# Decay factors of the scans in a PSUM bank, and one modulation row block in SBUF

**Profiler page.** One profiled execution on the slowest core, in us unless ns is written; L12 is line 12 of the kernel. 1 busy time (PEld: TensorE's weight loads), 2 busy tenths in 40 slices (PEclk: granted clock), 3 DMA queues, 4 the chain that ended last, 5 costly groups with the idle time before them and its releaser, 6 DMA issues.

```text
span 463.3 us, 5084 instructions; the slowest of 8 cores (458.1 to 463.3 us)
## 1 busy us (share of the span) xinstructions
PE 414.6 (89%) x2038; PEld 350.6 (76%) x2038; DVE 309.3 (67%) x432; ACT 150.6 (33%) x212; POOL 100.7 (22%) x70
## 2 busy tenths in 40 slices
PE   5966999875579908999999999999999999999997
PEld 5745788775479908888888888888888888888886
DVE  3999829999576926874646364576464634873847
ACT  2454362241555621331313051404040523140400
POOL 1624527777234680000000000000000000110000
PEclk9897899977889967999999999999999999999999
DMA  7990202000400000252222222252222222162002
GB/s 130 290 330 9 90 3 91 1 1 10 173 1 1 8 23 17 91 183 91 92 91 93 91 91 92 91 181 92 91 92 91 92 91 92 59 213 92 0 1 91
DMA packets 8799, 40.03 MB, mean 86 GB/s; under 512 B 1226, under 2 KB 2118, under 8 KB 4680
## 3 DMA queue, kind: packets, MB, share of 16 engines
q1 hardware_dynamic: 7448, 30.27, 19.4%
q0 software_dynamic: 1328, 9.44, 5.8%
HBM read 38.13 MB, written 1.05 MB: 85 GB/s over the span
## 4 chain that ended last, share of the span: by engine, by line
PE 69%; DVE 17%; DMA 6%; ACT 3%; SPq 2%; issue 1%; POOL 1%; DVEq 0%; ACTq 0%
PE psum L152 21%; PE psum L153 21%; PE psum L154 21%; DMA temporal<-x 4%; PE psum L1563 3%; DVE x_prefix L1043 3%; DVE trace L1043 2%; DMA raw<-in_wg 2%; DVE last_state L1047 1%; DVE x_prefix L1029 1%; DVE trace L1029 1%; DVE trace L1053 1%; SPq L430 1%; DVE soma L875 1%; POOL w_lo L707 1%
## 5 line engine op out<-in xcount | busy, mean ns | idle before, releaser
L152 PE MATMUL psum<-a_hi,w_hi 128*128 128x512 f32 (+4 forms) x572 | 214.8, 376 | 39.5 <-DVE a_lo L1154 13.4
L153 PE MATMUL psum<-a_lo,w_hi 128*128 128x512 f32 (+4 forms) x572 | 211.9, 370 | 0.0
L154 PE MATMUL psum<-a_hi,w_lo 128*128 128x512 f32 (+4 forms) x572 | 211.3, 369 | 0.0
L152 PEld LDWEIGHTS psum<-a_hi,w_hi 128*128 128x128 f32 x572 | 113.0, 198 | 59.4 <-POOL w_lo L707 13.0
L154 PEld LDWEIGHTS psum<-a_hi,w_lo 128*128 128x128 f32 x572 | 112.7, 197 | 17.7
L153 PEld LDWEIGHTS psum<-a_lo,w_hi 128*128 128x128 f32 x572 | 113.1, 198 | 17.1
L1183 DVE SCALAR_TENSOR_TENSOR a_lo<-psum,a_hi 128x512 fp32r<-128x512 f32 x48 | 32.8, 689 | 79.9 <-ACT a_hi L686 79.9
L686 ACT ACTIVATE a_hi<-psum 128x512 fp32r<-128x512 f32 x48 | 28.3, 597 | 145.0 <-PE psum L154 144.8
L482 ACT ACTIVATE w_hi<-raw 128x2048 fp32r<-128x2048 f32 x27 | 51.6, 1909 | 14.7 <-DMA raw<-in_swi 6.4
L1188 DVE TENSOR_TENSOR w_lo<-raw,w_hi 128x2048 fp32r<-128x2048 f32 x21 | 47.9, 2281 | 0.0
L724 POOL DMA_INDIRECT raw<-in_wi,row_at x4 | 3.8, 948 | 179.1 <-DVE x_prefix L1197 179.1
(11 more groups left out here) (198 smaller groups left out, 381.4 us busy)
## 6 DMA issues: line engine op xcount, KB each, us to landing
raw<-in_swi SPq DMA_DIRECT2D x8, 1024.0 KB, 4.8
raw<-in_swo SPq DMA_DIRECT2D x8, 1024.0 KB, 4.8
raw<-in_g SPq DMA_DIRECT2D x3, 1024.0 KB, 4.8
x_prefix<-in_xp SPq DMA_DIRECT2D x4, 256.0 KB, 8.8
raw<-in_wg SPq DMA_DIRECT2D x4, 256.0 KB, 8.6
raw<-in_wg SPq DMA_DIRECT2D x1, 1024.0 KB, 13.2
x<-in_xo SPq DMA_DIRECT2D x1, 1024.0 KB, 15.0
trace<-in_xt SPq DMA_DIRECT2D x1, 1024.0 KB, 13.9
```

What stands on the lines that cost most here:

```text
L152: pe.matmul(out, w_hi, x_hi, start=start, stop=False)
L153: pe.matmul(out, w_hi, x_lo, start=False, stop=False)
L154: return pe.matmul(out, w_lo, x_hi, start=False, stop=stop)
```

**Starting point.**

| | before |
|---|---|
| three runs | 465.26, 465.59, 473.81 us |
| median | 465.59 us |
| the profiled execution | 465.5 us, span of its slowest core 463.3 us |
| spans of the 8 cores | 458.1 to 463.3 us |
| busy: PE, DVE, ACT, POOL | 414.6, 309.3, 150.6, 100.7 us |
| DVE scans at line 1043 | 8 with mean 1605 ns, 8 with mean 1511 ns |
| chain that ended last | PE 69%, DVE 17%, DMA 6%, ACT 3%, POOL 1% |

**Reference program.**

```python
def causal_ema(b, tau_raw):
    alpha = exp(-softplus(tau_raw))
    h[t] = alpha * h[t-1] + b[t]            # over t, for every batch and feature
    return h

ctx    = causal_ema(x, tau_ctx)             # x: 4 x 1024 x 512
wg     = sigmoid(concat[x, ctx] @ Wg.T + bg)
gated  = x * wg
h1     = gelu(x @ Wn1.T + bn1)
mod    = 0.5 + sigmoid(h1 @ Wn2.T + bn2)    # D = 4 modulations per token
traces = [causal_ema(gated * mod[..., d], tau_raws[d]) for d in range(4)]
temporal = sum_d traces[d] * softmax(blend, 0)[d]
gate   = sigmoid(temporal @ Wtemp.T + btemp)
soma   = gelu(x @ Wsoma.T + bsoma)
x = x + layernorm((soma * gate) @ Wout.T) * gamma + beta
# then a selected linear layer, a reaction-diffusion step and three MLPs
...
```

**Patch.** The decay factors, computed once into the SBUF tile `alpha`, are copied into the first columns of PSUM bank 7, and the scans take their decay from there, spread over the 512 tokens. The fourth modulation lay in that bank until now: ScalarE's addition of 0.5 writes it to a row buffer in SBUF instead (a part of the tile `misc`), and does so first of the four. The context's decay is copied once near the start, all five after the fourth modulation has left the bank; TensorE waits for the context scans before it writes the bank.

```diff
@@ -114,6 +114,7 @@
 PRE_BANK = (1, 2, 3, 4)
 MOD_PRE_BANK, CARRY_BANK = 5, 4
 MOD_BANK = (0, 5, 6, 7)
+DECAY_BANK = MOD_BANK[D - 1]
 WG_BANK = (1, 2, 3)
 
 
@@ -214,6 +215,7 @@
     wn1 = misc[:, 1, 0:NT]
     h1 = misc[:, 1, 0:NT]
     std, rstd = misc[:, 0, :], misc[:, 1, :]
+    last_mod = misc[:, 0, 0:NT]
 
     bg_hi, bg_parts, ones_rows = co_lo[0:2, 0, 0:E], co_hi[0:2, 0, 0:E], co_hi[0:2, 1, 0:P]
     head_in = (x_prefix[:, 0, 0:512], x_prefix[:, 3, 0:512])
@@ -243,6 +245,7 @@
     total, inverse, share = sb("total", [P, 1]), sb("inverse", [P, 1]), sb("share", [P, MLPS])
     is_first, is_second = col("is_first"), col("is_second")
     psum = ctx.enter_context(nc.psum_tensor("psum", [P, 8, 512], F32))
+    decay = psum[:, DECAY_BANK, 0:1 + D]
 
 
     small_loaded, labels_loaded = sem("small_loaded"), sem("labels_loaded")
@@ -540,9 +543,10 @@
             act.wait_ge(mod_group, n + 1)
             act_chain(act.activation(psum[:, MOD_BANK[n], :], psum[:, MOD_BANK[n], :], ACT.Sigmoid, bias=col("bn2", n)))
         act_settled()
-        for n in range(D):
-            act.activation(psum[:, MOD_BANK[n], :], psum[:, MOD_BANK[n], :], ACT.Identity, bias=half[:, 0:1])\
-               .then_inc(mod_done, 1)
+        act.wait_ge(bg_split, 1)
+        for n in reversed(range(D)):
+            act.activation(last_mod[:, :] if n == D - 1 else psum[:, MOD_BANK[n], :], psum[:, MOD_BANK[n], :], ACT.Identity,
+                           bias=half[:, 0:1]).then_inc(mod_done, 1)
         sigmoid_wg(0)
         weight_hi(TEMP)
 
@@ -860,6 +864,8 @@
         settled()
         chain(dve.reciprocal(alpha[:, :], alpha_tmp[:, :]))
         settled()
+        chain(dve.tensor_copy(decay[:, 0:1], alpha[:, 0:1]))
+        settled()
 
         def extra_tokens():
             dve.tensor_copy(x[:, :, HEAD0:HEAD1 + 1], x_prefix[:, :, 0:2])
@@ -872,7 +878,7 @@
 
 
         def context(dst, src, k, start):
-            return dve.tensor_tensor_scan(dst, alpha[:, 0:1].to_broadcast([P, NT]), src, start, ALU.mult, ALU.add)
+            return dve.tensor_tensor_scan(dst, decay[:, 0:1].to_broadcast([P, NT]), src, start, ALU.mult, ALU.add)
 
         for k in range(K):
             dve.wait_ge(xp_loaded[k], 16)
@@ -1019,14 +1025,17 @@
             dve.wait_ge(t_hi_done, k + 1)
             dve.tensor_tensor(t_lo[:, k, OWN], temporal[:, k, OWN], f(t_hi[:, k, OWN]), ALU.subtract).then_inc(t_lo_done, 1)
 
+        dve.wait_ge(mod_done, 1)
+        chain(dve.tensor_copy(decay, alpha[:, :]))
         dve.wait_ge(mod_done, D)
+        settled()
         for k in range(K):
             tr, g = trace[k % 2], gated[:, k % 2, :]
             dve.wait_ge(gated_done, k + 1)
             if k >= 2:
                 dve.wait_ge(temporal_done, k - 1)
             for n in range(D):
-                ins = dve.scalar_tensor_tensor(out=tr[:, n, 0:NT], in0=psum[:, MOD_BANK[n], :], scalar=blend_w[:, n, k:k + 1],
+                ins = dve.scalar_tensor_tensor(out=tr[:, n, 0:NT], in0=psum[:, MOD_BANK[n], :] if n < D - 1 else last_mod[:, :], scalar=blend_w[:, n, k:k + 1],
                                                in1=g, op0=ALU.mult, op1=ALU.mult)
                 if n < D - 1:
                     chain(ins)
@@ -1040,7 +1049,7 @@
                     dve.wait_ge(step, steps[0] - (D - 2) + n)
                 else:
                     dve.wait_ge(gated_used, k + 1)
-                ins = dve.tensor_tensor_scan(tr[:, n, 0:NT], alpha[:, 1 + n:2 + n].to_broadcast([P, NT]), tr[:, n, 0:NT],
+                ins = dve.tensor_tensor_scan(tr[:, n, 0:NT], decay[:, 1 + n:2 + n].to_broadcast([P, NT]), tr[:, n, 0:NT],
                                              start_state[:, k, n:n + 1], ALU.mult, ALU.add)
                 ins.then_inc(scanned, 1)
             dve.wait_ge(scanned, (k + 1) * D)
@@ -1393,6 +1402,7 @@
 
         pe.wait_ge(h1_lo_done, 2)
         pe.wait_ge(mod_pre_in, 1)
+        pe.wait_ge(co_done, K)
         for n in range(D):
             three_passes(pe, psum[:, MOD_BANK[n], :], wn2_hi[:, cols_of(n)], wn2_lo[:, cols_of(n)], h1_hi[1], h1_lo[1],
                          True, True).then_inc(mod_group, 1)
```

**After the run.** Run time went down by 1.4%.

The changed kernel took 458.87 us (median of four runs, 458.5 to 459.85), a ratio to the kernel before of 0.9862, 95% interval [0.9835, 0.989]: about 6.4 us less. In the profiled executions the span of the slowest core went from 463.3 us (core 2) to 457.7 us (core 6). Some executions of these kernels took much longer (473.81, 476.69 and 503.51 us, the last two with a granted clock down to 0.87 and 0.79 on one die against about 0.95 on the other); the ratios leave such executions out, the medians keep them.

The account below looks back on a forecast made before the run. VectorE was taken to bound 68 to 122 us, TensorE the rest. Middle chunks 1.6, last chunk 2, first chunk's scans 1.6, less 1.0 and 0.7, made 3.5 us, taken as 2.8: 462.8 us, between 460.3 and 465.7.

Parts of the forecast that it names:

- A scan with its decay in PSUM behaves like the multiplications with a PSUM input: Trace scans on VectorE: 1.25 us always instead of up to 2.24 us, with GpSimd not held up either.
- 0.8 us for each of the middle chunks: Second and third chunk: four scans go from about 6.0 to 5.0 us, taken as 0.8 us gain each.
- 0.7 us off the sum for small copies that go on losing to GpSimd: Deduction for small copies still losing to GpSimd: the net 3.5 us is taken as 2.8 us.
- The last chunk gives about 2 us: Last chunk: GpSimd's addition falls from 2.15 to about 1.1 us and a second scan is freed; about 2 us gain.
- The fourth multiplication costs 1.0 us in the first chunk: First chunk: reading only SBUF, it waits for GpSimd's 4.61 us subtraction, pushing 0.7 and 0.35 us of work behind it.
- 0.7 us in the others together: Other chunks: each fourth multiplication may meet a GpSimd operation; a cost of 0.7 us for all.
- Nothing comes from the context scans at the start: Near the kernel's start: the context scans wait for loads, so no gain comes from them.
- The rest is only shifted: Outside the VectorE stretch: TensorE bounds the rest, which is only shifted in time.

**Why the prediction had the main wait right and its sum too small.**

The main cause of the gain of 6.4 us (458.87 us, ratio 0.9862 [0.9835, 0.989]) is that the scans of the traces, with their decay in PSUM, no longer shut GpSimd out and are no longer shut out by it. With everything else of the change kept and all scans reading their decay from SBUF again, the kernel took 466.18 us; with only the context's scans doing so, 458.9 us. So 7.3 us hang on where the traces' scans find their decay. In the same comparison the kernel before took 464.35 us and the whole change 458.58 us: the room in PSUM is paid for with 1.8 us, the fourth modulation in SBUF. And with GpSimd's products and additions cut from 512 to 4 tokens, SBUF and PSUM decays gave 27.4 and 27.5 us from first to last scan, where the full kernels have 34.1 and 28.9 us.

Point by point:

- **A scan with its decay in PSUM behaves like the multiplications with a PSUM input, 1.25 us always.** Right. The longest of the 16 took 1283 ns, where 2248 ns were seen before. The page "SBUF — State Buffer" of the Trainium skill, section "Who interferes with whom", says that a VectorE instruction with at most one SBUF input, outside the two-port modes, does not contend with GpSimd, and that one with two SBUF inputs contends with a GpSimd instruction that reads SBUF. The traces agree: before the change four multiplications with a PSUM input took 2.73 us together beside a subtraction of 4.61 us on GpSimd; after it the one that now reads only SBUF took 3.56 us and ended about half a microsecond behind that subtraction.
- **0.8 us for each of the middle chunks, and 0.7 us off the sum for small copies that go on losing to GpSimd.** This is the step that failed, and most of it lies in the copies. From one chunk's first scan to the next one's it was 10.27, 10.04 and 10.03 us before and 8.44, 8.52 and 8.40 us after, 1.5 to 1.8 us each, 5.0 us in all. The four scans gave 1.0 us (5.79 to 4.80; in the first chunk 1.8, 6.60 to 4.81). The copy of four elements behind them gave another 0.6 us in each of these three chunks, 1.9 us in all, where the prediction had 0.7 us of loss: it took 1.07 us before and 0.41 to 0.46 us after. It still waits for GpSimd's second addition and ends with it, but GpSimd, no longer held up, had begun that addition 0.9 us sooner against the scans (1.7 us in the first chunk), and was nearly done with it when the copy came.
- **The last chunk gives about 2 us.** Nearly right: 14.5 us to 12.7 us from the last scan to the last low part of the traces. The last scan went from 2.22 to 1.25 us, and the copy's wait behind the long subtraction from 4.33 to 3.49 us, as GpSimd's addition in front of that subtraction fell from 2.15 to 1.26 us. The wait of 5.02 us that followed stayed 5.04.
- **The fourth multiplication costs 1.0 us in the first chunk and 0.7 us in the others together.** Too small in the first chunk: 1.9 us. About half of it is the wait for the long subtraction. The other half was not foreseen: the small operations behind it now run into GpSimd's next gate product, and one of 16 elements took 1.09 us instead of 0.17. But 0.8 us of that came back at once, as the first chunk's scans no longer met this product: with their decay still in SBUF they took 5.81 us instead of 6.60. With the SBUF multiplication put first of the four, the head of the stage was 7.4 us instead of 9.05, but the chunks behind lost 1.4 us and the kernel took 458.28 us, no different from the change. In the other chunks the estimate was right: from the first multiplication to the first scan it was 2.64 us in each before, and 3.22, 2.74 and 2.64 us after, 0.7 us together.
- **Nothing comes from the context scans at the start, as they wait for loads.** Right for the cores whose weights came late, wrong as a general sentence. Where the last chunk of the gate's weights was taken up by 14.3 us, the first low part of the hidden layer came about 2.7 us earlier than before (at 36.9 to 37.8 us instead of 39.6 to 40.8), as the held scans (2.30 us instead of 1.22) had been on its path. In the kernel's time this could not be shown: with the context scans' decay back in SBUF it took 458.9 us against 458.58 us, intervals overlapping.
- **The rest is only shifted.** Right: 341 us from the end of the stage to the end of the core, before and after, within 1.5 us.

Put together, the prediction's 2.8 us stand against 4.9 us that the trace shows in the stage on every core: 3.8 us from the scans of the first three chunks, 1.9 us from the copies and 1.8 us from the last chunk, less 1.9 and 0.7 us for the fourth multiplication. The copies alone are 2.6 us off their forecast, more than the whole difference; the other errors partly cancel. The time, 458.87 us, came out below its range of 460.3 to 465.7. What lies between 4.9 and 6.4 us was not settled. The same kernel measured a second time was 5.8 us below the one before; the interval of the ratio is 2.6 us wide, the last chunk of the gate's weights is taken up between 13 and 20 us depending on the core, and the front's part on the slowest core could not be separated from that.

**What to carry to other kernels.**

Where VectorE and GpSimd both work in SBUF, look for VectorE instructions of one form whose durations fall in two groups; here the longer group was waiting for a GpSimd instruction, and moving one of its two inputs to PSUM, even a single column that is spread over the row, freed both engines. Price it from both sides: the freed engine's own chain moves forward too, and small operations behind it wait less; here that was 0.6 us a chunk beside the scans' 1.0. Then look at what had to leave PSUM to make room, since it now waits, and everything directly behind it meets GpSimd at another moment.

**What the runs showed of the hardware.**

- A scan of 512 elements took 1.25 us with its decay in SBUF or in PSUM when GpSimd's products and additions were cut to 4 tokens, and the PSUM operand made it no faster; all of the gain is waiting.
- The wait goes both ways and does not depend on how small the waiting instruction is: a GpSimd addition of 4 columns took 1.09 us beside scans with an SBUF decay and 0.20 us beside scans with a PSUM decay, and a VectorE copy of 4 elements took 3.49 to 4.34 us behind a subtraction on GpSimd.
- Two SBUF inputs are not the only case that waits. That copy reads one array in SBUF and writes one, and so does the operation on 16 elements (a multiplication by a scalar of each partition) that took 2.04 us in the kernel before, to the end of the long subtraction, and 0.23 us in the changed kernel.
- With both engines busy the scans did not lose at each of GpSimd's instructions; the two engines took turns. In the second chunk of the kernel before, the third scan held GpSimd's first addition (2.19 us instead of 1.28), that addition held the fourth scan (2.24 us instead of 1.25), this scan held the second addition (2.01 us instead of 1.28), and the second addition held the copy (1.07 us).
